# Attention: the exponentials of odd units rounded by GpSimd, four score banks in a ring, scores four units ahead

### What does this kernel compute?

```python
att = jax.nn.softmax(jnp.einsum('bthd,bshd->bhts', q, k), axis=-1)
o = jnp.einsum('bhts,bshd->bthd', att, v).reshape(B, T, D)
```

### Which lines change?

For odd units ScalarE writes only the float32 exponential (now into the scratch buffer), and GpSimd makes the 16-bit high half by a copy and then the low half. The rings of float32 and of 16-bit exponentials grow from 3 to 4 and from 5 to 7. Scores run four units ahead instead of three. Banks 0, 1, 6 and 7 form one ring, which score units and turned output rows take in the order of use; a bank is waited for by what held it four uses earlier.

```diff
--- before.py
+++ after.py
@@ -59,8 +59,8 @@
 QK_SCALE = HD ** -0.5
 MASKED = -60000.0
 MASK_GAIN = 2048.0
-R32, R16 = 3, 5
-AHEAD = 3
+R32, R16 = 4, 7
+AHEAD = 4
 PAGE = 5160
 EXPERTS = 4
 VH = 2 * (HD + 1)
@@ -155,10 +155,10 @@
 
         def exps32(x, v, w):
             at = v // 2 % R32 * 500
-            return page[x["p"]][0:P, at:at + w]
+            return scratch[0:P, at:at + w]
 
         def exps16(x, v, w, part):
-            at = R32 * 500 + (2 * (v % R16) + part) * (PROB // 2)
+            at = (2 * (v % R16) + part) * (PROB // 2)
             return page[x["p"]][0:P, at:at + PROB // 2].bitcast(F16)[:, 0:w]
 
         def values(x):
@@ -276,6 +276,7 @@
         s_exp = sem("s_exp")
         d_low = sem("d_low")
         p_low = sem("p_low")
+        p_high = sem("p_high")
         s_pv = sem("s_pv")
         v_ld = [sem(f"v_ld{i}") for i in range(2)]
         o_rec = sem("o_rec")
@@ -407,7 +408,8 @@
                    for x in ATT]
         E_TWINS = (twin[0], twin[3])
         BASE = 16
-        S_BANKS, M_BANKS, O_BANKS = (0, 1, 7), (2, 5), (3, 4)
+        S_BANKS, M_BANKS, O_BANKS = (0, 1, 6, 7), (2, 5), (3, 4)
+        NS = len(S_BANKS)
 
 
 
@@ -423,6 +425,23 @@
                 elif e + after - nu == u and before:
                     yield before, c
 
+        def score_uses(x):
+
+
+            nu = len(x["units"])
+            order = [(h, h // 2, h % 2) for h in range(H)]
+            uses = [("unit", x["u0"] + u) for u in range(AHEAD)]
+            for h in range(H):
+                for u in range(nu):
+                    if u + AHEAD < nu or h + 1 < H:
+                        uses.append(("unit", x["u0"] + h * nu + u + AHEAD))
+                    for hd, c in pairs_due(x, u, 4, order[h], order[h - 1] if h else None):
+                        uses.append(("rows", x["p0"] + NC * hd[1] + c))
+            for u in range(nu, nu + 6):
+                for hd, c in due(x, u, 4, order[H - 1], None):
+                    uses.append(("rows", x["p0"] + NC * hd[1] + c))
+            return uses
+
         def head_loop(body):
 
             order = [(h, h // 2, h % 2) for h in range(H)]
@@ -445,6 +464,18 @@
 
             return [page[x["ring"]][:, 0:KD * N].bitcast(F16)[:, (4 * par + j) * N:(4 * par + j + 1) * N]
                     for j in range(4)]
+
+        USES = [use for x in ATT for use in score_uses(x)]
+        USE = {use: k for k, use in enumerate(USES)}
+
+        def score_bank(kind, n):
+
+            return bank[S_BANKS[USE[kind, n] % NS]]
+
+        def held(kind, n):
+
+            k = USE[kind, n]
+            return USES[k - NS] if k >= NS else None
 
         block = ctx.enter_context(nc.Block())
 
@@ -660,6 +691,9 @@
                         if n % 2:
                             w = sum(piece[2] for piece in x["units"][u][1])
                             pool.wait_ge(s_exp, n + 1 + 3)
+                            pool.wait_ge(s_pv, n - R16 + 1 + R16)
+                            pool.tensor_copy(exps16(x, n, w, 0), exps32(x, n, w)).then_inc(p_high, 1)
+                            pool.wait_ge(p_high, n // 2 + 1)
                             pool.tensor_tensor(exps16(x, n, w, 1), exps32(x, n, w), exps16(x, n, w, 0),
                                                ALU.subtract).then_inc(p_low, 1)
                             if n % 4 == 1 and 0 < h < H - 1 and steps:
@@ -899,17 +933,24 @@
                         mm = pe.matmul(o, l, r, start=(m == 0), stop=(m == len(todo) - 1), skip_group_check=True)
                     mm.then_inc(a_mm, 1)
 
+                def bank_free(kind, n):
+
+                    was = held(kind, n)
+                    if was and was[0] == "rows":
+                        pe.wait_ge(o_ev, was[1] + 1 + 1)
+                    elif was and was[1] % 2:
+                        pe.wait_ge(s_exp, was[1] + 1 + 3)
+                    elif was:
+                        pe.wait_ge(d_low, was[1] // 2 + 1 + 2)
+
                 def scores(hd, u):
 
                     h, i, par = hd
                     k_both, k_high, q_high, q_low = operands(x, par)
                     c, pieces = units[u]
                     n = x["u0"] + h * nu + u
-                    b = bank[S_BANKS[n % 3]]
-                    if (n - 3) % 2:
-                        pe.wait_ge(s_exp, n - 3 + 1 + 3)
-                    else:
-                        pe.wait_ge(d_low, (n - 3) // 2 + 1 + 2)
+                    b = score_bank("unit", n)
+                    bank_free("unit", n)
                     todo = []
                     for s, n0, w, at, diagonal in pieces:
                         t0 = CH[c][0] + n0
@@ -969,9 +1010,9 @@
 
                     n = x["p0"] + NC * hd[1] + c
                     pe.wait_ge(o_norm, x["b0"] + NC * hd[0] + c + 1 + 2)
-                    pe.wait_ge(o_ev, n + 1)
+                    bank_free("rows", n)
                     for j in range(CH[c][1] // P):
-                        mm = pe.transpose(bank[6][:, j * P:(j + 1) * P], out_rows(x, c)[:, j * 128:(j + 1) * 128],
+                        mm = pe.transpose(score_bank("rows", n)[:, j * P:(j + 1) * P], out_rows(x, c)[:, j * 128:(j + 1) * 128],
                                           ident[0:P, 0:P])
                     mm.then_inc(o_tr, 1)
 
@@ -1187,13 +1228,11 @@
                     h, i, par = hd
                     n = x["u0"] + h * nu + u
                     w = sum(piece[2] for piece in x["units"][u][1])
-                    b = bank[S_BANKS[n % 3]]
+                    b = score_bank("unit", n)
                     act.wait_ge(s_sc, n + 1)
                     if n % 2:
                         act.wait_ge(p_low, n // 2 - R32 + 1 + R32)
-                        act.activation(exps32(x, n, w), b[0:P, 0:w], ACT.Exp, scale=QK_SCALE)
-                        act.wait_ge(s_pv, n - R16 + 1 + R16)
-                        act.activation(exps16(x, n, w, 0), b[0:P, 0:w], ACT.Exp, scale=QK_SCALE).then_inc(s_exp, 1)
+                        act.activation(exps32(x, n, w), b[0:P, 0:w], ACT.Exp, scale=QK_SCALE).then_inc(s_exp, 1)
                     else:
                         act.wait_ge(s_pv, n - R16 + 1 + R16)
                         act.activation(exps16(x, n, w, 0), b[0:P, 0:w], ACT.Exp, scale=QK_SCALE)
@@ -1203,7 +1242,7 @@
                     n, (n0, w) = x["p0"] + NC * hd[1] + c, CH[c]
                     act.wait_ge(o_tr, n + 1 + NC)
                     act.activation(page[x["o"]][:, 0:KD * N].bitcast(F16)[:, bass.ds(hd[1] * N + n0, w)],
-                                   bank[6][:, 0:w], ACT.Copy).then_inc(o_hi, 1)
+                                   score_bank("rows", n)[:, 0:w], ACT.Copy).then_inc(o_hi, 1)
 
                 def head(hd, before, after):
 
@@ -1563,7 +1602,7 @@
                 dve.wait_ge(row_ld, 16 * (a + 2))
                 dve.memset(values(x).rearrange("p h s c -> p (h s) c")[:, :, HD:HD + 1], 1.0)
                 dve.memset(values(x).rearrange("p h s c -> p (h s) c")[:, :, VH - 1:VH], 0.0)
-                dve.memset(page[x["p"]][0:P, R32 * 500:R32 * 500 + R16 * PROB].bitcast(F16).rearrange(
+                dve.memset(page[x["p"]][0:P, 0:R16 * PROB].bitcast(F16).rearrange(
                     "p (s n) -> p s n", n=PROB)[:, :, 500:PROB], 0.0)
                 for par in range(2):
                     last = dve.memset(operands(x, par)[1][HD:HD + NT, :], 1.0 / QK_SCALE)
@@ -1589,7 +1628,7 @@
                     if n % 2 == 0:
                         w = sum(piece[2] for piece in units[u][1])
                         dve.wait_ge(s_exp, n + 1 + 3)
-                        dve.tensor_tensor(exps16(x, n, w, 1), bank[S_BANKS[n % 3]][0:P, 0:w], exps16(x, n, w, 0),
+                        dve.tensor_tensor(exps16(x, n, w, 1), score_bank("unit", n)[0:P, 0:w], exps16(x, n, w, 0),
                                           ALU.subtract).then_inc(d_low, 1)
 
                 def maxima(h, par, e):
@@ -1635,7 +1674,7 @@
                     hi, lo = (page[x["o"]][:, 0:KD * N].bitcast(F16)[:, bass.ds(hd[1] * N + (p * KD * N + n0), w)]
                               for p in range(2))
                     dve.wait_ge(o_hi, n + 1)
-                    dve.tensor_tensor(lo, bank[6][:, 0:w], hi, ALU.subtract).then_inc(o_ev, 1)
+                    dve.tensor_tensor(lo, score_bank("rows", n)[:, 0:w], hi, ALU.subtract).then_inc(o_ev, 1)
 
                 def head(hd, before, after):
 
```

### What does the profiler show before the change?

The page is one execution under the profiler, slowest core; times in us unless marked ns, Lnnn a source line. Parts: engine busy times, 40 slices in busy tenths (PEclk is TensorE's granted clock), DMA queues, the critical chain, the costliest instruction groups (busy, mean ns, idle before and its releaser), DMA issues.

```text
span 2042.6 us, 41718 instructions
## 1 busy us (share of the span) xinstructions
PE 1738.6 (85%) x13975; PEld 1122.3 (55%) x13975; DVE 1148.1 (56%) x1874; ACT 939.5 (46%) x1714; POOL 799.1 (39%) x775
## 2 busy tenths in 40 slices
PE   3699999779995797988898977788888888849998
PEld 2366565435555454666654556664556666525565
DVE  6566565630058446888833366773578887583200
ACT  2233333322110644888764436672268888235400
POOL 5576666431300501544473014334035444594000
PEclk9899999989995698999999989998999999859999
DMA  4576676410001411212111012223111212221000
GB/s 111 153 189 168 159 180 164 98 40 16 21 0 66 162 30 32 51 28 52 48 45 44 19 35 60 64 56 118 43 42 43 50 29 53 91 77 32 0 25 25
DMA packets 79614, 139.02 MB, mean 68 GB/s; under 512 B 31200, under 2 KB 37122, under 8 KB 78712
## 3 DMA queue, kind: packets, MB, share of 16 engines
q1 hardware_dynamic: 40828, 76.68, 15.0%
q0 software_dynamic: 35840, 41.15, 7.8%
q10 hardware_dynamic: 2800, 19.20, 2.5%
HBM read 93.18 MB, written 12.80 MB: 52 GB/s over the span
## 4 chain that ended last, share of the span: by engine, by line
PE 57%; DVE 24%; DMA 5%; issue 5%; ACT 4%; SPq 2%; POOL 1%; DVEq 1%; ACTq 0%; POOLq 0%
PE twin L694 19%; DVE mxs L1600 10%; PE twin L722 6%; PE twin L772 5%; PE twin L922 5%; DVE pages L1592 4%; PE twin L795 4%; PE twin L778 3%; PE twin L899 3%; DMA pages<-pages 3%; PE twin L1008 3%; PE twin L844 2%; PE twin L950 2%; SPq L496 1%; PE twin L828 1%
## 5 line engine op out<-in xcount | busy, mean ns | idle before, releaser
L663 POOL TENSOR_TENSOR pages<-pages 125x500 f16<-125x500 f32 x260 | 290.0, 1115 | 642.6 <-ACT pages L1196 642.2
L694 PE MATMUL twin<-pages,slots 128*128 128x500 f16 (+1 forms) x2304 | 421.9, 346 | 32.3 <-DVE pages L1309 7.5
L922 PE MATMUL twin<-pages 128*125 128x500 f16 (+7 forms) x1312 | 330.0, 350 | 56.8 <-DVE pages L1592 51.0
L1600 DVE TENSOR_REDUCE mxs<-twin 125x1 f32<-125x500 f32 (+2 forms) x544 | 328.1, 640 | 73.6 <-PE twin L899 73.2
L694 PEld LDWEIGHTS twin<-pages,slots 128*128 x2304 | 227.4, 99 | 226.9 <-issue 53.1
L1309 DVE TENSOR_TENSOR pages<-scratch,pages 128x500 f32 (+1 forms) x180 | 131.6, 743 | 251.0 <-ACT pages L1060 244.7
L639 POOL DMA_INDIRECT pages<-proj_d,turns x160 | 198.8, 1243 | 109.6 <-PE twin L778 56.0
L899 PE MATMUL twin<-pages 128*125 128x500 f16 (+3 forms) x624 | 179.9, 351 | 50.6 <-DVE mxs L1600 30.1
L1592 DVE TENSOR_TENSOR pages<-twin,pages 125x500 f16<-125x500 f32 x260 | 171.7, 662 | 77.1 <-ACT twin L1200 76.8
L619 POOL TENSOR_SCALAR stage<-stage 128x512 f32<-128x512 f32 x113 | 85.5, 756 | 303.4 <-DMA stage<-in_spinT 154.1
L1194 ACT ACTIVATE pages<-twin 125x500 f32<-125x500 f32 x260 | 156.3, 601 | 97.0 <-PE twin L922 94.7
(11 more groups left out here) (193 smaller groups left out, 2354.7 us busy)
## 6 DMA issues: line engine op xcount, KB each, us to landing
pages<-pages SPq DMA_DIRECT2D x144, 156.2 KB, 3.0
pages<-in_eaT SPq DMA_DIRECT2D x40, 250.0 KB, 5.3
stage<-in_m1T SPq DMA_DIRECT2D x16, 256.0 KB, 6.0
stage<-in_m2T SPq DMA_DIRECT2D x16, 256.0 KB, 2.7
pages<-pages SPq DMA_DIRECT2D x12, 317.4 KB
turns<-pages SPq DMA_DIRECT2D x12, 317.4 KB
stage<-in_wihT SPq DMA_DIRECT2D x12, 256.0 KB, 3.2
stage<-in_whhT SPq DMA_DIRECT2D x12, 256.0 KB, 2.7
```

The costliest lines, as they stand in the source:

```text
L663: pool.tensor_tensor(exps16(x, n, w, 1), exps32(x, n, w), exps16(x, n, w, 0), ALU.subtract).then_inc(p_low, 1)
L694: mm = pe.matmul(bank[c][:, 0:w], slot(u)[:, s, k, bass.ds(i * 128, 128)], split(xp)[:, r, k, n0:n0 + w], start=(m == 0), stop=(m == len(t ...
L922: mm = pe.matmul(o, l, r, start=(m == 0), stop=(m == len(todo) - 1), skip_group_check=True)
L1600: dve.tensor_reduce(mxs[:, par, t:t + len(pieces), k0 // 500], b[0:P, 0:len(pieces) * w].rearrange("p (a n) -> p a n", a=len(pieces)), AX. ...
```

### How fast was the old version?

| what | value |
|---|---|
| time, median of three runs (range) | 2046.87 us (2046.13 to 2048.93) |
| the profiled execution: time, span | 2044.92 us, 2042.6 us |
| mean granted clock of TensorE, share of full speed | 0.941 |
| busy share: TensorE, VectorE, ScalarE, GpSimd | 85%, 56%, 46%, 39% |
| stretch 1597 to 1623 us: VectorE, ScalarE busy | 22.58 us, 21.60 us of 26.00 us |
| stretch 1623 to 1634.5 us: ScalarE, VectorE busy | 10.70 us, 8.36 us of 11.50 us |
| last head of the third attention, L1194 to next L1194 | 1728.45 to 1730.36 us |

### What happened to the run time?

The edit hardly moved the run time (+0.49%).

| | before | after |
|---|---|---|
| median of seven runs each (range) | 2048.34 us (2040.28 to 2053.15) | 2056.68 us (2053.26 to 2061.33) |
| ratio to the kernel before, 95% interval | | 1.0049 (1.0032 to 1.0066) |
| span of the profiled execution | 2042.6 us | 2057.8 us |

The change made the kernel slower by half a per cent, about 10 us (0.0049 x 2048; the medians are 8.3 us apart). The prediction said 2031 us.

A forecast was written before the change was run, and what follows sets the result against it. VectorE was taken to fill the maxima stretch at 2.37 us a pair, so gain was left to the changes of head: some 0.7 us for each of 21, 15 us, giving 2031 us, between 2013 and 2046 us.

The forecast's parts named there:

- changes of head: Between heads, where TensorE waits for banks and operands: some 0.7 us gained at each of 21, 15 us together.
- free earlier: At the change of head, scores four ahead ask for the first score unit one unit sooner, from a bank released earlier.
- The wait for the shifts: Next head's first scores need the shifts, ending about when that unit starts today in one kind of head; nothing counted there.
- The 1.04 us wait for a bank: TensorE before scores at a change of head, bank freed by a late low half; 1.0 to 1.4 us gain counted.
- The other half of this step: At the change of head, TensorE waits 1.60 us for maxima operands; a sooner first score unit starts their transfers sooner.
- the cast: GpSimd's rounding of odd units: 0.67 us beside 1.13 us of subtraction, 1.9 us a pair, hidden against 2.37 us.
- the last head of an attention: ScalarE sets 1.91 us a pair there today; GpSimd takes its place, and the gain is nearly nothing.
- The way to end slower: Weight splitting on GpSimd, late low halves stalling TensorE, plus earlier shifts wait: about 2056 us; slower by over 0.2%, chance 0.12.
- The maxima stretch: 17 of 25 units of a head in first and third attention: VectorE fills 2.37 us a pair, no gain expected.

### Why was the prediction wrong?

The prediction forecast 2031 us, a gain of 15 us; the change made the kernel slower by 0.49% (0.32% to 0.66%), 2056.68 us against 2048.34 us.

**The main cause.** The change raised the lookahead to four units together with the ring of four banks, and put the output rows into the same ring. The fourth bank was therefore never spare. With the ring of four kept and scores only three ahead the kernel took 2010.3 us, 1.8% under the kernel before and some 46 us under the changed one, and TensorE's scores waited 1.9 us for VectorE's low halves in all, where the changed kernel's waited 59.4 us. Where the time went is shown by three parts of the attentions, added up from the traces (us, one execution each). The maxima stretches are the 21 stretches from the first to the last maximum computed for a next head, the changes of head the 18 stretches between two of these, and the last heads run from the shifts to VectorE's last low half:

| | before | after | four banks, three ahead | before, rows left out | after, rows left out |
|---|---|---|---|---|---|
| maxima stretches | 412.2 | 430.4 | 395.3 | 402.1 | 397.9 |
| changes of head | 177.3 | 181.7 | 165.6 | 170.0 | 166.7 |
| last heads | 73.6 | 65.5 | 67.7 | 72.2 | 62.8 |

Two losses, at the output rows and at the shifts, turned a gain into a loss.

**Output rows in a full ring: not in the prediction.** It named the bank that scores would find "free earlier" and never counted that output rows now take a place in the ring. With such a place taken, the next scores need the bank of a unit that is still to be weighed, and in TensorE's program products that are ready stand behind these scores. Behind one block of output rows it stood 0.52 us and then 1.57 us, and ScalarE's copies of rows waited 58.2 us in all, 10.9 us before. With output rows left out of both kernels the changed one took 2005.1 us and the old one 2023.3 us: a gain of 18.2 us. So the rows cost the changed kernel about 28 us more than the old one, 18 us and the 10 us of the measured loss. This is the step that failed: a term of some 28 us was missing from the sum.

That the forecast gain, 15 us, is close to the 18.2 us without rows is luck. The prediction drew nearly all of it from the changes of head, 0.7 us for each of 21. Without rows the 18 changes of the table gave 3.3 us in all. The three last heads, with the change of head that each begins with, gave 9.4 us, where the prediction counted some 2 us, and the maxima stretches 4.2 us, where it counted nothing. The gain that it foresaw at the changes of head came with three units ahead in four banks: 11.7 us.

**The wait for the shifts: seen, but counted as nothing.** The prediction noted that the next head's first scores, one unit sooner, would meet the shifts "about when" these end, and counted nothing for those heads. Standing early was not free: the product of the unit at hand, which used to run in that time, now stands behind the wait in TensorE's program. The waits for the shifts went from 3 (at the start of each attention) to 12, 5.4 to 19.5 us, 1.6 us for each of nine changes of head. At one of them the stall of 1.68 us was followed by 6.80 us at 1.2 GHz (granted clock 0.50), with 500-column score pairs at 1.07 instead of 0.61 us; at five others the clock fell for some 3.4 us, at three not at all. With the first scores of a head issued one unit later and all else kept, these nine waits were gone and the kernel took 2048.51 us, 1.0008 of the kernel before (0.9993 to 1.0024): asking for the next head's scores a unit sooner cost some 8 us.

The Trainium skill ("TensorE: Matmul & The Clock Gate", Part 1) says of this clock that "the default state is throttled, and activity releases the throttle"; the trace agrees at the longest of these stretches, with 0.50 behind the stall and 1.00 in the 6.80 us after that, and at three of the nine stalls the clock stayed at 1.00.

**The 1.04 us wait for a bank.** The prediction counted 1.0 to 1.4 us in every second change of head for a bank free earlier. As the lookahead grew with the ring, scores still ask for the bank of the unit that is about to be weighed, and the waits for VectorE's low halves did not shrink: 51.0 us before, 59.4 us after. With output rows left out they did, from 47.9 to 28.2 us, so it was the rows that used up what the fourth bank gave. Only three ahead in four banks removed nearly all of them (1.9 us). The other half of this step held: with the next head's first scores sooner, the operands of the head behind it came sooner, and TensorE's wait for them fell from 19.6 to 6.8 us, about as much as the new waits for the shifts took.

The Trainium skill ("Perfetto Trace Analysis", Optimization Strategy) says that the same gap, repeated on the engine that should be saturated, can mean that there is not enough on-chip memory for the next tile. The repeated gaps ahead of the scores agree: 51.0 us of them with three banks three ahead, 1.9 us with four banks three ahead.

**GpSimd: the cast right, the last heads too small.** The cast takes 592 ns (0.67 us were estimated), TensorE's products waited 2.8 us in all for GpSimd's low halves (2.6 us before), and GpSimd's rounding alone, on the kernel before, gave 0.9982 (0.9968 to 0.9997), about 4 us. The prediction gave the last head of an attention nearly nothing; the three together took 8 us less, 4 us less with the rounding alone. In the third attention the last head went from 30.9 to 28.3 us, turn of the maxima to the start of the last normalisation:

```profile
1718.60:1749.50 30.90, 27.72 (x437) 20.45 (x437) 14.74 (x28) 27.90 (x58) 17.10 (x17) 1.00 0.01 2
```

```profile
1734.60:1762.90 28.30, 25.28 (x433) 20.06 (x433) 14.87 (x28) 21.55 (x42) 24.51 (x30) 1.00 0.01 2
```

The columns are length, then busy time of PE, PEld, DVE, ACT and POOL, the first line before, the second after: ScalarE was busy 27.90 of 30.90 us and is busy 21.55 of 28.30 us, GpSimd now 24.51 us. GpSimd's two passes follow one another there without a gap, in 1.76 us a pair of units where ScalarE's four took 1.91 us:

```profile
1742.00 0.60 POOL L695 CAST pages<-scratch 125x500 f16<-125x500 f32 x1
...
1743.76 0.60 POOL L695 CAST pages<-scratch 125x500 f16<-125x500 f32 x1
```

So GpSimd took ScalarE's place, as forecast, but at a shorter pace. Whether TensorE, busy 25.28 us, would allow a shorter one still was not tested.

**The way to end slower.** The prediction's 2056 us for that case met the time in part by luck: it rested on weight splitting making GpSimd's low halves late, and with the rounding back on ScalarE and the rest of the change kept the kernel was slower still, 2064.51 us. Its other half, the earlier wait for the shifts, was real.

**The maxima stretch: right in part of the heads only.** The prediction expected no gain there, because VectorE fills it at 2.37 us a pair of units. The pairs in the rows took 2.36 us before and after, but they are of an odd head. In an even head of the third attention VectorE had idle time already before; the change added to it, and with the ring of four and scores three ahead more than half of it went (before, after, three ahead; columns as above):

```profile
1565.70:1589.36 23.66, 20.88 (x286) 15.54 (x282) 20.99 (x36) 17.67 (x35) 12.85 (x14) 1.00 0.08 19
```

```profile
1570.62:1595.53 24.91, 21.05 (x288) 15.82 (x284) 21.07 (x36) 14.46 (x28) 19.32 (x23) 1.00 0.03 10
```

```profile
1542.54:1564.53 21.99, 20.56 (x286) 15.01 (x282) 20.78 (x36) 13.41 (x26) 17.50 (x21) 1.00 0.08 21
```

VectorE's work is the same in all three, 20.8 to 21.1 us. Over the 21 stretches the change lost 18 us here, more than anywhere else, and three ahead in four banks gained 17 us.

What stays open: how much of the 8 us is the half clock, how much the stall itself, and how much the bank that is spare at a change of head when its first scores come later, as no run separated them. The mean granted clock was 0.940 in the changed kernel and 0.943 with the first scores later (medians of 7 and 12 executions), so an estimate of the clock's part is 6 us at most (0.003 x 2050). Against the kernel before, at 0.939 (23 executions), the clock explains none of the loss.

### What carries over to other kernels?

Here a ring bought slack by the buffers that it had beyond the lookahead: with four banks, three units ahead took 2010.3 us and four ahead 2056.68 us. When a second kind of tile joins a ring, walk through the order of use around it, and ask for each producer step which consumer it now waits for, and whether that lies behind work that the producer itself must still issue. An early wait in an engine's program holds up what stands behind it, so put a step that needs a late result after the work that does not. And when a time comes out near a forecast, add up the parts that the forecast was made of: here 18.2 us without rows looked like the 15 us foreseen, and lay elsewhere.

### What did the runs show of the hardware that was not expected?

A single stall of TensorE of 1.68 us was followed by 6.80 us at a granted clock of 0.50. Length alone does not tell it. Two stalls of 1.67 us at changes of head in the first attention, ahead of the same scores, went different ways: behind the first the score pair took 0.89 us and the clock was down, behind the second it took 0.61 us and the clock was up. The rows of the two stalls, and the view of the stretch behind each:

```profile
858.79 0.89 PE L963 MATMUL twin<-pages 128*125 128x500 f16 x2 [1.67 <-DVE pages L1651]
...
996.09 0.61 PE L963 MATMUL twin<-pages 128*125 128x500 f16 x2 [1.67 <-DVE pages L1651]
```

```profile
858.90:862.30 3.40, 3.40 (x30) 2.37 (x30) 1.69 (x4) 1.65 (x3) 1.35 (x3) 0.51 0.42 95
996.00:999.50 3.50, 3.41 (x50) 2.68 (x51) 1.87 (x4) 1.85 (x4) 1.60 (x3) 1.00 0.44 99
```

The stall of 1.57 us behind the output rows, too, lies in a stretch (1595.80 to 1628.00 us) that shows 1.00 throughout.
